# A two-layer graph attention kernel: the late stages run without their two steps of delay

## The diff under test

`LATE` goes from 2 to 0, and `CATCH_UP` becomes empty. `late_of(s)` is then the window s itself in every step, so that the late stages of a tile come two steps earlier relative to the loads, from tile 0 on, and no step carries two windows. From step 40 on the order of the work is the same in both kernels. The order of instructions on GpSimd is the same throughout.

```diff
-LATE = 2
-CATCH_UP = (30, 40)
+LATE = 0
+CATCH_UP = ()
```

## The computation

```python
def _L0_gnn_ref(h, adj, W, a):           # layer 1: a1, a2 are the halves of a
    Wh = h @ W
    e = (Wh @ a1)[:, None] + (Wh @ a2)[None, :]
    e = jax.nn.leaky_relu(e, negative_slope=0.2)
    scores = jnp.where(adj > 0, e, -9e15)
    attention = jax.nn.softmax(scores, axis=1)
    return jax.nn.elu(attention @ Wh)

h = jnp.maximum(_layernorm(x, axis=-1), 0.0)      # x is 8192 x 64, adj is 8192 x 8192 int32
x = x + _L0_gnn_ref(h, adj, L0_gnn_W, L0_gnn_a)
h = jnp.maximum(_layernorm(x, axis=-1), 0.0)
x = x + _L1_gnn_ref(h, adj, L1_gnn_a)             # the same with h itself in place of Wh, and relu
```

## Where the time went without the edit

| what | value |
|---|---|
| median of 3 runs | 1083.78 us (1081.96 to 1088.83) |
| profiled execution, its own time | 1081.1 us |
| profiled execution, span | 1079.4 us |
| TensorE busy | 746.6 us, 69% |
| ScalarE busy | 731.6 us, 68% |
| VectorE busy | 617.2 us, 57% |
| GpSimd busy | 450.8 us, 42% |
| device memory read | 281.73 MB |

### One profiled run, no edit

The page is one execution under the profiler, slowest core; times in us unless marked ns, Lnnn a source line. Parts: engine busy times, 40 slices in busy tenths (PEclk is TensorE's granted clock), DMA queues, the critical chain, the costliest instruction groups (busy, mean ns, idle before and its releaser), DMA issues. The chain is left out here.

```text
span 1079.4 us, 21059 instructions
## 1 busy us (share of the span) xinstructions
PE 746.6 (69%) x6254; PEld 533.8 (49%) x6317; DVE 617.2 (57%) x3888; ACT 731.6 (68%) x1011; POOL 450.8 (42%) x608
## 2 busy tenths in 40 slices
PE   0796676677686767668676776667766166887776
PEld 0574545555454544444444444444444155776665
DVE  7724264333567656556655666565657743476765
ACT  5445254567899998789978998888883223455443
POOL 1003276120342432343433333333435477777773
PEclk9957678876889888878987888898895566888876
DMA  8629887577899999999999999999950122222221
GB/s 347 267 94 166 304 297 248 219 274 284 330 423 418 420 417 422 420 350 412 422 419 343 418 423 417 421 417 401 406 207 13 21 27 33 31 41 40 43 37 36
DMA packets 50965, 289.51 MB, mean 268 GB/s; under 512 B 27072, under 2 KB 28992, under 8 KB 34336
## 3 DMA queue, kind: packets, MB, share of 16 engines
q1 hardware_dynamic: 31936, 274.85, 62.9%
q0 software_dynamic: 10688, 11.14, 6.3%
q10 hardware_dynamic: 8224, 2.13, 2.6%
HBM read 281.73 MB, written 6.36 MB: 267 GB/s over the span
## 5 line engine op out<-in xcount | busy, mean ns | idle before, releaser
L762 ACT ACTIVATE signs<-adj,minus_half 128x4096 bf16<-128x4096 int32 x128 | 473.6, 3701 | 68.3 <-DMA adj<-in_adj 26.0
L1497 PE MATMUL packed<-signs,weights 128*128 128x512 bf16 x1024 | 313.6, 463 | 86.0 <-ACT signs L762 81.3
L623 POOL DMA_INDIRECT rows<-table,index_all x167 | 161.0, 964 | 179.6 <-DVE index_all L1075 96.9
L1497 PEld LDWEIGHTS packed<-signs,weights 128*128 128x128 bf16 x1024 | 111.1, 114 | 236.8 <-ACT signs L762 95.3
L1002 DVE MAX8 found<-packed 128x8 f32<-128x256 f32 (+1 forms) x136 | 49.6, 408 | 264.9 <-PE packed L1497 264.8
L633 POOL DMA_INDIRECT adj<-table,index_all x167 | 158.8, 951 | 60.2 <-issue 60.2
L665 POOL TENSOR_SCALAR pair_b<-pair_b 128x128 f32<-128x128 f32 x32 | 17.3, 541 | 232.4 <-ACT pair_b L815 232.3
L1521 PE MATMUL edges_ps<-values,place 128*128 128x3 f16 x1560 | 46.0, 165 | 65.1 <-DVE place L1098 59.0
L1541 PE MATMUL s_ps<-identity,adj 128*128 128x128 f32 x226 | 61.7, 396 | 40.9 <-DMA adj<-table,index_all 40.7
L774 ACT ACTIVATE scores<-scores,shift 128x256 f32<-128x256 f32 (+4 forms) x126 | 68.5, 544 | 28.3 <-DVE shift L1144 28.2
L1541 PEld LDWEIGHTS s_ps<-identity,rows 128*128 128x128 f32 x334 | 72.0, 246 | 18.6 <-issue 8.7
(11 more groups left out here) (176 smaller groups left out, 1468.2 us busy)
## 6 DMA issues: line engine op xcount, KB each, us to landing
adj<-in_adj SPq DMA_DIRECT2D x128, 2048.0 KB, 15.7
rows<-table,index_all POOLq DMA_INDIRECT x167, 6.5
adj<-table,index_all POOLq DMA_INDIRECT x167, 2.6
table<-table SPq DMA_DIRECT2D x32, 65.0 KB, 16.0
out<-x_all SPq DMA_DIRECT2D x16, 128.0 KB
table<-table ACTq DMA_DIRECT2D x1, 1820.0 KB, 46.9
x_all<-in_x SPq DMA_DIRECT2D x1, 1792.0 KB, 7.4
table<-table ACTq DMA_DIRECT2D x1, 260.0 KB, 5.1
```

Source lines behind the costliest of these rows:

```text
L623: G.indirect_dma_start(chunk_rows(L, cur, c), None, table_d[L.n], bass.IndirectOffsetOnAxis(ap=col(index_all, cur.chunk + c), axis=0)).the ...
L762: A.activation(signs[h][:, :], adj[cur.par][:, h * HALF:(h + 1) * HALF], ACT.Sign, bias=minus_half[:, :], accum_out=col(degree_all, 2 * cu ...
L1497: last = T.matmul(packed[cur.par][:, :], weights[:, bit * P:(bit + 1) * P], signs[h][:, b * WORDS:(b + 1) * WORDS], start=False, stop=(bit ...
```

## Timing with the edit

Slower: a run takes 1.9% more time than it did.

The changed kernel takes 1105.22 us (median of 4 executions, 1101.89 to 1106.22) against 1083.33 us for the kernel before: 21.9 us more, a ratio of 1.0187 with an interval of 1.0146 to 1.0228. The forecast was 1095 us, with a range of 1085 to 1105, so the measured time lies at the very upper end of the range. All medians are taken over fast executions: one execution with the catch-up steps at 14 and 15, at 1286.74 us, was slow and is left out.

A forecast was written before the change was run, and what follows sets the result against it. Adjacency load bounds the affected stages from about 284 us, order of work within a step before that. Sum: 1083.8 + 20 (head) - 9 (double steps gone) = about 1095 us, range 1085 to 1105.

The forecast's parts named there:

- The first term: Wide tiles, head of the kernel: tile 0's scores in step 4 wait for gathered rows; about +19 to +20 us.
- the second: Narrow tiles, 440 to 600 us: the two steps carrying two sets of late stages go, giving back about 9 us.
- The matmul needs all 19 chunks, which land at about 156 us: Step 4, TensorE: first score matmul blocks until tile 0's last gather, issued at 149.83, lands some 6.5 us later.
- From there the stretch of wide tiles continues as before, 4 us earlier but two steps behind, +20 us: Head after step 4's matmul: each missing step is made up later at the load's 10.0 us; +20 us, less 4.
- About 3 us for heavier tiles: Wide tiles: heavier tiles packed beside the scores, whose second groups already hold the casts up, add about 3 us.
- The stretch 440 to 600 us would take 150.8 us at 418 GB/s, so about 9 us come back: Narrow tiles: 63.0 MB, moved at 394 GB/s before, would move at 418 without the double steps; about 9 us less.
- The end and the second layer stay the same: Tail and second layer: no change in time.
- The strongest case for a faster kernel: Wide tiles: earlier gathers and 15 us steps turning into 10 us halve the loss, 9 us return; 1083 us or below.

## Afterwards

### Why the prediction was right in direction and half in size

The prediction said slower, 1095 us, by two terms: +19 to +20 us among the wide tiles because TensorE would stand in step 4 until tile 0's gathered rows arrive, and -9 us among the narrow tiles because no step carries two sets of late stages. Measured were 1105.22 us, at the upper end of its range of 1085 to 1105. The first term had the right mechanism and was some 4 to 5 us too small; the second did not exist. Both misses point the same way, so they did not cancel.

The main cause of the outcome. Without the delay, the scores of the widest tile stand in step 4, and they need its 19 chunks of gathered rows. GpSimd can't start these gathers before the table is stored at about 128 us, and it issues one per 1.25 us. The rows are there at 154.4 us, and until then two engines stand with other work queued behind the instruction that waits. TensorE waits 12.7 us, from 141.7, with the second half of the sign packing behind. ScalarE stands 24.6 us before its first activation on these scores, with the casts of the next tile behind. Step 4 takes 47.8 us instead of 16.6. At tile 14 the changed kernel is 24.3 us late, and it ends 23.9 us late in the trace, 21.9 in the medians.

Two runs show that this costs time. With that one matmul group moved behind the packing the kernel took 1095.98 us, 9.2 less. With tile 0's rows gathered without waiting for the table (from other data, the wait then 4.0 us) it took 1095.37 us, 9.9 less. The Trainium skill, "PSUM — Partial Sum Buffer", section "Engine vs sequencer instructions", states that matmuls start and complete in program order; the trace agrees, since no matmul of the packing runs between 141.7 and 154.36 although the second half of the signs is cast by 132.6.

The rest, 12.5 us over the kernel before with the early rows and 14.2 with the matmuls moved (each against the kernel before measured beside it), was not isolated by a run of its own. The traces show what is left in both: the casts of tile 5 still stand behind ScalarE's work on tile 0's scores. With the matmuls moved ScalarE stood 24.9 us there and cast tile 5 at 164.0, with the early rows it stood 15.6 and 10.6 us and cast it at 165.6. In the kernel before, steps 4 and 5 (16.6 and 10.7 us) carried no scores at all, tile 5 was cast at 141.0 and tile 6 at 151.7, and so the two steps of delay let the wide tiles' loading and packing run on ahead of the gathers. That this order on ScalarE is the whole of the rest is argued from the traces and not shown.

Step by step:

- "The matmul needs all 19 chunks, which land at about 156 us": it started at 154.36. The step held, with some luck in the time: the 19th gather was issued 1.3 us later than in the kernel before, and its rows were there 3.2 us after that and not 6.5. With one step of delay, and twice the adjacency loaded beside the gathers, they came at 160.3.
- "From there the stretch of wide tiles continues as before, 4 us earlier but two steps behind, +20 us": this nearly held. Tile 5 of the changed kernel is cast at 173.0, tile 7 of the kernel before at 175.6, so 2.6 us earlier, and the two steps that are missing, made up in steps 12 and 13, cost 20.4 us (287.6 to 308.0).
- "About 3 us for heavier tiles": this term was mis-sized. Steps 5 to 10 took 105.0 us where steps 7 to 12 before took 98.2, so 6.8 us. The weighted sum of tile 0 is the largest part: 10.3 us at a granted clock of 0.50, against 5.9 us at 1.00 (rows below). Which part of the 6.8 us is the clock's stays open, since a run with TensorE kept busy in 7.2 us of the wait did this sum in 6.5 us and step 6 in 22.7 us in place of 25.3, and still ended at 1104.51 us.
- "The stretch 440 to 600 us would take 150.8 us at 418 GB/s, so about 9 us come back": this step failed, and it is most of the miss. The 418 was read from 284 to 440 us and carried over to a later stretch. There the load ran slower in both kernels that have no double steps: with the delay kept and both catch-up steps taken out it moved 403 GB/s from 460 to 780 us, as the changed kernel does (404), and the kernel before does too (404), since it makes its dips good with 416 to 420 GB/s after each. Without the catch-up steps the last cast came 1.1 us sooner, not 9, and in the changed kernel the way from tile 14 to the last cast took 520.6 us against 520.1.
- "The end and the second layer stay the same": from the last cast to the end it took 275.7 us before and 274.7 after, as forecast.
- The strongest case for a faster kernel, in which the wide tiles absorb half of the loss while the 9 us come back, did not happen in either part.

The stretch of tile 0's weighted sum, in the kernel before and in the changed kernel (us, busy time of PE, PEld, DVE, ACT, POOL, clock, DMA share, GB/s):

```profile
208.80:214.70 5.90, 5.90 (x51) 5.60 (x50) 1.70 (x13) 3.46 (x6) 0.00 (x0) 1.00 0.06 22
...
208.40:218.70 10.30, 10.30 (x52) 10.11 (x50) 1.85 (x13) 4.52 (x5) 3.77 (x4) 0.50 0.07 13
```

Open is why the load falls from 420 to about 403 GB/s from some 460 us on, and why in the kernel before it is back at 416 to 420 behind each stall. The share of the gather queue in the engines' time rises with it (1.9% of 340 to 380 us, 4.0% of 660 to 700 us in the changed kernel, for the same 256 packets; in the kernel before, at 422 GB/s from 660 to 700 us, it was 1.7%). No run isolated this.

### What to carry to other kernels

In this kernel a delay between stages was worth what it hid at the one widest item. So ask for each wait that a stage brings when its data can be there at the earliest, in clock time, and what stands behind the waiting instruction in its engine's list, on every engine that needs the data. Where it can't be delayed, put the instruction that waits behind the work that doesn't need it; here this, done on TensorE alone, was worth 9 of 22 us. And a dip in a saturated load is a cost only as far as the load doesn't run faster afterwards than a load without the dip would; compare the whole stretch, or a run without the dips.

### What the runs showed of the hardware that was not expected

- A saturated load of 2 MB pieces has no single rate: with a DMA share of 1.01 it moved 420 GB/s from 340 to 460 us and 402 to 404 GB/s later in the same kernel. In the kernel before, which stalls the load twice, it was at 416 GB/s from 484 to 564 us and at 420 from 604 to 684 us.
- The same 19 gathers, issued at the same pace, were complete at 154.4 us with 4.19 MB of adjacency loaded beside them and at 160.3 us with 8.39 MB; the median from issue to landing was 3.3 us from 128 to 158 us in the first case and 5.0 us from 128 to 162 us in the second.
- From tile 17 to the last cast, all eight kernels took between 487.6 and 491.9 us, whatever their delay and their catch-up steps.
